# First attention: ACT applies the three norms and the scale and shift of the rotated queries, DVE makes their factors

## The chip, the core and the metric

The kernel runs on one core of a Trainium2 chip. The core has four computing engines, each with its own instruction queue: TensorE (PE, matrix products and transposes), VectorE (DVE), ScalarE (ACT) and GpSimd (POOL). SyncE (SP) issues most DMA transfers. Each engine executes its queue in order, and the engines wait for each other through semaphores. Time is device time in microseconds (us) of one launch.

## The reference

Two layers, each an attention and a mixture of experts over the same 4096 tokens (4 batches of 1024, width 128). Only the first attention concerns the change. Per batch:

```python
xn = _layernorm(x)                                  # "x" norm
z = _ln(xn, ln1_w, ln1_b)                           # "z" norm, scale and shift per channel
qk = _silu(z @ Wqk.T + bqk)                         # 32 channels
v = _silu(z @ Wv.T + bv)                            # 256 channels
heads = qk[..., None, :] * gamma + beta             # four heads of queries and keys
quad_q, lin_q, quad_k, lin_k = map(_rope, (heads[..., i, :] for i in range(4)))
quad_att = einsum("bgid,bgjd->bgij", qq, qkk) / 64 + bias    # in groups of 64 tokens
quad_out = einsum("bgij,bgje->bgie", relu(quad_att) ** 2, vg)
lin_out = einsum("bgnd,bde->bgne", lq, einsum("bgnd,bgne->bde", lk, vg) / n)
out = (_silu(z @ Wg.T + bg) * (quad_out + lin_out)) @ Wo.T + bo
x = x + _ln(out, ln2_w, ln2_b) + experts(xn)        # "y" norm
```

The rotation is `x*cos + swap(x)*sin`: the kernel computes the queries twice, as QA and, with the halves of the channels swapped, as QB.

## The kernel before, in words

The program is written by hand, engine by engine: what stands first in an engine's block is executed first, and each step waits for the semaphores named ahead of it. The first attention loops over the 4 batches of 1024 tokens: three passes of a hardware loop in which each engine works on batch b and, at the end, prepares batch b+1 (`more`), then a last pass. The time in which batch b ends and b+1 begins is called a hand-over here; there are three.

A norm works on 8 tiles of 128 tokens x 128 channels (`SB` = 8). `norm_stats` takes the statistics of each tile on DVE (ST, then mean and variance MV, then VE = variance + eps). ACT's `std` takes the root SD. `norm_apply` on DVE makes RS = 1/SD and applies (x - mean) * RS to the 8 tiles, one instruction each, at L583: XN from X (norm x), Z from XN (norm z), YT in place (norm y).

One batch runs like this:

- PE transposes XN into PA and Z into PB (`head`). ACT copies PA to XF (L937). DVE scales PB by ln1_w and ln1_b to ZF (L622), ACT copies ZF to ZTH (L941) in the reduced format that PE reads fast, DVE makes the remainder ZTL (L627).
- PE projects ZTH and ZTL, three products for each: QA into PB, QB into PC, V into PD and PA, the gates G into PB and PC (L321 to L323). PC first holds the routing scores of the experts. ACT reads them for SIG (a sigmoid, L955) and DVE for BI (L629, after SIG); PE's projection into PC waits for both.
- ACT takes QA and QB through Silu (L957, L959). DVE applies gamma and beta (L636, L638: `tensor_scalar` with two operands from columns of COLS), multiplies by COS and SIN (L640, L642) and adds (L645). SP copies rows of QA to QQ. DVE adds the bias to V (L648, L651).
- PE makes the transposes of the keys (L1165), the products in groups (L1171), KV (L1177) and the outputs (L1186, L1188). DVE picks the experts and gates the outputs (OG, L697). PE transposes the expert weights into PD, ACT copies them to CWT (L973), and PE multiplies OG by Wo into PD, L1200, which waits for CWT and both OG.
- DVE adds the bias to YT (L709) and takes the norm of y. POOL multiplies and adds ln2_w and ln2_b and adds YT to X (L491 to L495), then splits XF of the next batch into XTH and XTL (L504, L506). In the last batch DVE does the three steps of POOL's.

At a hand-over DVE's order is: OG of the first half; statistics and application of x for b+1; OG of the second half; statistics and application of z; YT, statistics of y; ZF; application of y; ZTL; BI. After the attention come the first experts (L748 to L768 on DVE), the second attention and the second experts, which the change leaves alone.

Of the kernel before, what the change touches and what calls it, by code (L numbers as in the profile page):

```python
# [7 lines left out]
ALU = mybir.AluOpType  # L8
ACT = mybir.ActivationFunctionType
# [4 lines left out]
P = 128  # L14
# [23 lines left out]
def build_program(nc, a, out):  # L38
# [3 lines left out]
    SB = N // P  # L42
# [38 lines left out]
    with ctx:  # L81
# [61 lines left out]
        SD = sb("keep", "SD", [P, SB])  # L143
        RS = sb("keep", "RS", [P, SB])


# [164 lines left out]
        def nth(n=0, c=0):  # L311

            return n + (c + 1)
# [249 lines left out]

        def norm_stats(e, pre, x_of, n):

            for s in range(SB):
                last = nc.vector.bn_stats(ST[:, s, :], x_of(s))
            last.then_inc(sem[pre + "_own"], 1)
            e.wait_ge(sem[pre + "_own"], nth(n * 3, 0))
# [4 lines left out]
            e.wait_ge(sem[pre + "_own"], nth(n * 3, 1))  # L574
            nc.vector.tensor_scalar(VE[:], MV[:, :, 1], EPS, None, ALU.add).then_inc(sem[pre + "_var"], 1)

        def norm_apply(e, pre, x_of, out_of, done, n):

            e.wait_ge(sem[pre + "_std"], nth(n))
            nc.vector.reciprocal(RS[:], SD[:]).then_inc(sem[pre + "_own"], 1)  # L580
            e.wait_ge(sem[pre + "_own"], nth(n * 3, 2))
            for s in range(SB):
                last = nc.vector.tensor_scalar(out_of(s), x_of(s), MV[:, s, 0:1], RS[:, s:s + 1],  # L583
                                               ALU.subtract, ALU.mult)
            last.then_inc(sem[done], 1)

        def x_sub(b, s):
            return X[:, bass.ds(b * SB + s, 1), :].rearrange("p s d -> p (s d)")

        @block.vector  # L590
        def _(dve):
# [18 lines left out]
            def x_apply(b):  # L610
                norm_apply(dve, "x", lambda s: x_sub(b, s), lambda s: XN[:, s, :], "xn", b)

# [4 lines left out]
            def z_apply(b):  # L617
                norm_apply(dve, "z", lambda s: XN[:, s, :], lambda s: Z[:, s, :], "z", b)

# [12 lines left out]
            def batch(b, more):  # L632


                dve.wait_ge(sem["qa"], nth(b))
                ts(QA[:], QA[:], COLS[:, 4:5], COLS[:, 5:6], ALU.mult, ALU.add).then_inc(sem["rope"], 1)  # L636
                dve.wait_ge(sem["qb"], nth(b))
                ts(QB[:], QB[:], COLS[:, 6:7], COLS[:, 7:8], ALU.mult, ALU.add).then_inc(sem["rope"], 1)  # L638
                dve.wait_ge(sem["rope"], nth(b * 4, 0))
                tt(QA[:], QA[:], COS[:], ALU.mult).then_inc(sem["rope"], 1)  # L640
                dve.wait_ge(sem["rope"], nth(b * 4, 1))
                tt(QB[:], QB[:], SIN[:], ALU.mult).then_inc(sem["rope"], 1)  # L642
                dve.wait_ge(sem["rope"], nth(b * 4, 2))
                dve.wait_ge(sem["rope"], nth(b * 4, 3))
                tt(QA[:], QA[:], QB[:], ALU.add).then_inc(sem["qr"], 1)  # L645
# [67 lines left out]
                if more:  # L713
                    turned_z(b + 1)
                norm_apply(dve, "y", lambda s: YT[:, s, :], lambda s: YT[:, s, :], "yn", b)
                if more:
# [72 lines left out]
            def e_stats(b):  # L789
                norm_stats(dve, "e", lambda s: x_sub(b, s), b)  # L790

# [133 lines left out]
        def _(act):  # L925
# [4 lines left out]
            def std(pre, b):  # L930
                act.wait_ge(sem[pre + "_var"], nth(b))
                fn(SD[:], VE[:], ACT.Sqrt).then_inc(sem[pre + "_std"], 1)

            def turned_x(b):
# [18 lines left out]
            def batch(b, more):  # L953
# [4 lines left out]
                act.wait_ge(sem["qs"], nth(b))  # L958
                fn(QB[:], PC[:], ACT.Silu, bias=COLS[:, 3:4]).then_inc(sem["qb"], 1)  # L959
                act.wait_ge(sem["vb1"], nth(b))  # L960
                fn(V[:, 0:4, :], V[:, 0:4, :], ACT.Silu).then_inc(sem["v1"], 1)
# [8 lines left out]
                if more:  # L970
                    std("x", b + 1)
                act.wait_ge(sem["cst"], nth(b))
                fn(CWT[:, bass.ds(b * N, N)], PD[0:E0, :], copy).then_inc(sem["cwt"], 1)  # L973
                if more:
                    std("z", b + 1)
                    turned_x(b + 1)
                if not more:
                    weights_high()
                std("y", b)
                if more:  # L980
                    high_z(b + 1)

            std("x", 0)
            std("z", 0)
            act.wait_ge(sem["c_in"], 16 * len(consts))
            turned_x(0)
# [124 lines left out]
        def _(pe):  # L1111
# [21 lines left out]
            def batch(b):  # L1133
# [21 lines left out]
                values(PA, 4, "v2p")  # L1155
                pe.wait_ge(sem["qa"], nth(b))
                project(PB, 2 * P + HV, "g0p")
                pe.wait_ge(sem["qb"], nth(b))
                project(PC, 3 * P + HV, "g1p")
# [309 lines left out]
```

## Time and profile before

| | us |
|---|---|
| median of 3 runs | 1704.59 |
| the runs | 1703.01, 1704.59, 1722.48 |
| the profiled execution | 1708.43 |
| its span, first to last instruction | 1706.6 |
| PE busy in the span | 1562.1 (92%) |
| DVE busy | 1408.3 (83%) |
| ACT busy | 1116.0 (65%) |
| POOL busy | 301.8 (18%) |

The span is shorter than the execution by 1.8 us, which lie before the first and after the last instruction. A busy share is a mean over stages with different limits; an engine that is full in one stage may wait in another.

### The profile page before, as it was taken

What the parts mean: (1) busy time and instruction counts of PE and PEld (TensorE: products, weight loads), DVE (VectorE), ACT (ScalarE), POOL (GpSimd) and SP (SyncE); (2) the same over time, 40 slices, a digit from 0 to 9 for tenths busy, and PEclk for the clock granted to TensorE, in tenths of its full rate; (3) what the DMA queues carried; (4) which work ended last, traced back from release to release, by engine and by line L of the source; (5) the groups of instructions that cost most, each with busy time, mean ns of one, the idle gap of its engine ahead of it and who ended that gap; (6) DMA issues with size and microseconds to landing.
All of it is one profiled execution on the core that took longest, in us unless ns stands there. A gap on an engine that the chain in (4) does not pass through costs nothing.

```text
span 1706.6 us, 34474 instructions
## 1 busy us (share of the span) xinstructions
PE 1562.1 (92%) x10042; PEld 956.4 (56%) x10042; DVE 1408.3 (83%) x2708; ACT 1116.0 (65%) x1458; POOL 301.8 (18%) x187
## 2 busy tenths in 40 slices
PE   3777669999999996699999999999999998999998
PEld 3555547877766765554444444444444336777776
DVE  5777779988888877689999999999999945666666
ACT  2222357877777774318888888888888885555565
POOL 0112300000000001140000000000000006777776
PEclk9787779999999997769999999999999999999999
DMA  9000037889998994731111111111111103233221
GB/s 297 10 9 3 9 96 158 170 165 167 167 164 171 168 162 147 269 107 40 40 39 39 39 38 38 39 44 38 38 38 38 40 15 95 77 87 86 80 85 51
DMA packets 98111, 152.02 MB, mean 89 GB/s; under 512 B 33856, under 2 KB 44424, under 8 KB 97160
## 3 DMA queue, kind: packets, MB, share of 16 engines
q1 hardware_dynamic: 88848, 134.67, 33.5%
q10 hardware_dynamic: 9216, 16.78, 3.3%
q8 instruction: 23, 0.38, 0.1%
q14 instruction: 24, 0.20, 0.0%
HBM read 134.22 MB, written 33.42 MB: 98 GB/s over the span
## 4 chain that ended last, share of the span: by engine, by line
PE 44%; DVE 13%; SPq 13%; issue 10%; ACT 2%; DMA 1%; DVEq 1%; POOL 0%; ACTq 0%; POOLq 0%
SPq L375 13%; DVE MX L862 10%; PE PD L1315 10%; PE PC L1330 7%; PE PD L1330 3%; PE PC L321 3%; PE PC L323 2%; PE PC L322 2%; PE PA L321 2%; PE PA L323 2%; PE PA L322 2%; PE PB L323 2%; PE PB L321 2%; PE PB L322 2%; PE PA L1299 2%
## 5 line engine op out<-in xcount | busy, mean ns | idle before, releaser
L862 DVE TENSOR_REDUCE MX<-PC 128x1 f32<-128x512 f32 x704 | 452.9, 683 | 10.7 <-PE PD L1330 5.7
L1048 ACT ACTIVATE EX<-PA 128x1024 f32<-128x1024 f32 x256 | 262.5, 1025 | 119.5 <-PE PA L1299 119.5
L1315 PE MATMUL PD<-EX,VA 128*32 128x256 f32 x4096 | 327.0, 391 | 2.5 <-ACT OSB L1053 0.7
L1330 PE MATMUL PC<-R,L 30*128 30x512 f32 x704 | 291.5, 508 | 6.2 <-ACT GTT L1040 2.0
L1048 ACT ACTIVATE EX<-PB 128x1024 f32<-128x1024 f32 x256 | 262.3, 1024 | 26.5 <-PE PB L1299 8.2
L560 POOL TENSOR_TENSOR HF<-AH,GB 128x512 f32<-128x512 f32 x128 | 209.6, 1640 | 147.8 <-DVE AH L905 147.6
L862 DVE TENSOR_REDUCE MX<-PD 128x1 f32<-128x512 f32 x320 | 219.0, 684 | 9.4 <-PE PD L1330 9.2
L768 DVE TENSOR_TENSOR HF<-SU,GB 128x512 f32<-128x512 f32 x256 | 176.9, 691 | 54.9 <-DMA GB<-gd 33.0
L1330 PEld LDWEIGHTS PC<-R,L 30*128 30x128 f32 x704 | 115.2, 186 | 152.7 <-DVE MX L862 123.2
L905 DVE SCALAR_TENSOR_TENSOR AH<-PB,COL,S 128x512 f32<-128x512 f32 x128 | 95.8, 749 | 121.0 <-ACT S L1092 113.1
L998 ACT ACTIVATE HH<-HF 128x512 fp32r<-128x512 f32 (+1 forms) x264 | 165.3, 626 | 38.2 <-DVE HF L768 35.5
L748 DVE TENSOR_TENSOR HL<-HF,HH 128x512 fp32r<-128x512 f32 (+1 forms) x264 | 180.6, 684 | 1.0 <-ACT HH L998 0.2
L1315 PEld LDWEIGHTS PD<-EX,VA 128*32 128x32 f32 x4096 | 80.7, 108 | 148.9 <-issue 86.6
L1330 PE MATMUL PD<-R,L 30*128 30x512 f32 x320 | 162.6, 508 | 0.1
L1299 PE MATMUL PB<-R,L 32*128 32x512 f32 x512 | 150.0, 471 | 0.0
L1299 PE MATMUL PA<-R,L 32*128 32x512 f32 x512 | 134.1, 476 | 0.0
L1011 ACT ACTIVATE SU<-PA 128x512 f32<-128x512 f32 x176 | 105.1, 598 | 43.6 <-PE PA L323 41.6
L321 PE MATMUL PC<-HH,WDH 128*128 128x512 f32 (+1 forms) x264 | 114.0, 432 | 19.2 <-DVE HL L748 11.4
L1074 ACT ACTIVATE HH<-HF 128x512 fp32r<-128x512 f32 x128 | 80.8, 632 | 75.3 <-POOL HF L560 74.4
L1092 ACT ACTIVATE S<-PA,COL 128x512 f32<-128x512 f32 x128 | 87.6, 685 | 44.0 <-PE PA L323 40.1
L530 POOL COPY VA<-V 128x256 f32 (+1 forms) x16 | 6.4, 402 | 577.7 <-PE PD L1315 577.6
L1330 PEld LDWEIGHTS PD<-R,L 30*128 30x128 f32 x320 | 59.3, 185 | 80.9 <-DVE MX L862 57.9
(238 smaller groups left out, 2736.8 us busy)
## 6 DMA issues: line engine op xcount, KB each, us to landing
GB<-gd SPq DMA_DIRECT2D x512, 128.0 KB, 6.3
GB<-gd ACTq DMA_DIRECT2D x64, 256.0 KB, 3.2
L<-lsc SPq DMA_DIRECT2D x16, 512.0 KB, 4.0
R<-rsc SPq DMA_DIRECT2D x16, 512.0 KB, 4.8
od<-OSB SPq DMA_DIRECT2D x32, 256.0 KB, 2.0
lsc<-phd SPq DMA_DIRECT2D x8, 512.0 KB, 4.6
rsc<-phd SPq DMA_DIRECT2D x8, 512.0 KB, 7.9
WUL_RAW<-in_w_up SPq DMA_DIRECT2D x1, 2080.0 KB, 10.2
```

What stands on the lines that cost most here:

```text
L321: nc.tensor.matmul(out, w[0], x[0], start=start, stop=False)
L375: sp.dma_start(GB[p % GBS][64 * i:64 * i + 64, :], gd[2 * p + i:2 * p + i + 1, bass.ds(n * TB, TB)].partition_broadcast(64)).then_inc(sem[ ...
L560: pool.tensor_tensor(HF1[p % 4][:], AH[p % 2][:], GB1[e % GBS1][:], ALU.mult).then_inc(sem["hf1"], 1)
L748: tt(HL[u % 3][0:M, :], HF[u % 3][0:M, :], HH[u % 3][0:M, :], ALU.subtract).then_inc(sem["lo"], 1)
L768: tt(HF[p % 3][:], SU[p % 2][:], GB[p % GBS][:], ALU.mult).then_inc(sem["hf"], 1)
L862: nc.vector.tensor_reduce(MX[gp][:, half, j, c4, h:h + 1], mb, AX.X, ALU.max).then_inc(sem["red"], 1)
L998: fn(HH[u % 3][0:M, :], HF[u % 3][0:M, :], copy).then_inc(sem["hi"], 1)
L1011: fn(SU[p % 2][0:M, :], bank(p % 3)[0:M, :], ACT.Silu).then_inc(sem["silu"], 1)
L1048: fn(EX1[(2 * k + pair) % 4][:], (PA, PB)[pair][:], ACT.Exp, scale=SCALE).then_inc(sem["exq"], 1)
L1299: last = mm((PA, PB)[pair][:, TB * jj:TB * jj + TB], L[par][rows, P * kc:P * kc + P], R[par][rows, TB * half:TB * half + TB], start=True, ...
L1315: last = mm(bank(7)[32 * j:32 * j + 32, q:q + TB // 2], VA[par][:, kc, j, :], EX1[(2 * k + j // 2) % 4][:, x:x + TB // 2], start=(kc == 0 ...
L1330: mm(mb, L[gp][32 * j:32 * j + MR, P * c:P * c + P], R[gp][32 * j:32 * j + MR, TB * h:TB * h + TB], start=True, stop=True).then_inc(sem["m ...
```

## The change

ACT now applies the three norms of the first attention, as x * RS + NM with both factors as columns of one value per partition; DVE only makes RS and NM = -mean * RS (`norm_factors`). ACT also applies gamma and beta to QA and QB, after both Silus; DVE's rotation begins with the product by COS. The norm of the second layer (`e_`) stays on DVE; what changes there is a count of semaphores.

```diff
+        NM = sb("keep", "NM", [P, SB])
...
+        def norm_factors(e, pre, n):
+
+            e.wait_ge(sem[pre + "_std"], nth(n))
+            nc.vector.reciprocal(RS[:], SD[:]).then_inc(sem[pre + "_own"], 1)
+            e.wait_ge(sem[pre + "_own"], nth(n * 4, 2))
+            nc.vector.scalar_tensor_tensor(out=NM[:], in0=MV[:, :, 0], scalar=-1.0, in1=RS[:],
+                                           op0=ALU.mult, op1=ALU.mult).then_inc(sem[pre + "_own"], 1)
...
             def x_apply(b):
-                norm_apply(dve, "x", lambda s: x_sub(b, s), lambda s: XN[:, s, :], "xn", b)
+                norm_factors(dve, "x", b)
...
             def z_apply(b):
-                norm_apply(dve, "z", lambda s: XN[:, s, :], lambda s: Z[:, s, :], "z", b)
+                norm_factors(dve, "z", b)
...
-                dve.wait_ge(sem["qa"], nth(b))
-                ts(QA[:], QA[:], COLS[:, 4:5], COLS[:, 5:6], ALU.mult, ALU.add).then_inc(sem["rope"], 1)
-                dve.wait_ge(sem["qb"], nth(b))
-                ts(QB[:], QB[:], COLS[:, 6:7], COLS[:, 7:8], ALU.mult, ALU.add).then_inc(sem["rope"], 1)
-                dve.wait_ge(sem["rope"], nth(b * 4, 0))
+                dve.wait_ge(sem["qa"], nth(b * 2, 1))
                 tt(QA[:], QA[:], COS[:], ALU.mult).then_inc(sem["rope"], 1)
-                dve.wait_ge(sem["rope"], nth(b * 4, 1))
+                dve.wait_ge(sem["qb"], nth(b * 2, 1))
                 tt(QB[:], QB[:], SIN[:], ALU.mult).then_inc(sem["rope"], 1)
...
-                norm_apply(dve, "y", lambda s: YT[:, s, :], lambda s: YT[:, s, :], "yn", b)
+                norm_factors(dve, "y", b)
...
+            def apply_norm(pre, x_of, out_of, done, b):
+                act.wait_ge(sem[pre + "_own"], nth(b * 4, 3))
+                for s in range(SB):
+                    last = fn(out_of(s), x_of(s), ACT.Identity, bias=NM[:, s:s + 1], scale=RS[:, s:s + 1])
+                last.then_inc(sem[done], 1)
...
                 fn(QB[:], PC[:], ACT.Silu, bias=COLS[:, 3:4]).then_inc(sem["qb"], 1)
+                act.wait_ge(sem["qa"], nth(b * 2, 0))
+                fn(QA[:], QA[:], ACT.Identity, bias=COLS[:, 5:6], scale=COLS[:, 4:5]).then_inc(sem["qa"], 1)
+                act.wait_ge(sem["qb"], nth(b * 2, 0))
+                fn(QB[:], QB[:], ACT.Identity, bias=COLS[:, 7:8], scale=COLS[:, 6:7]).then_inc(sem["qb"], 1)
...
                 if more:
                     std("x", b + 1)
+                    apply_x(b + 1)
                 act.wait_ge(sem["cst"], nth(b))
                 fn(CWT[:, bass.ds(b * N, N)], PD[0:E0, :], copy).then_inc(sem["cwt"], 1)
                 if more:
                     std("z", b + 1)
+                    apply_z(b + 1)
                     turned_x(b + 1)
                 if not more:
                     weights_high()
                 std("y", b)
                 if more:
                     high_z(b + 1)
+                apply_y(b)
```

How the order of work moves, at three places of a hand-over. ACT at the end of the loop, from the root of x on, in the kernel before:

```order
L932 ACTIVATE SD<-VE 128x8
L973 ISA
L973 ACTIVATE CWT<-PD 64x1024
L932 ACTIVATE SD<-VE 128x8
L937 ACTIVATE XF<-PA 128x1024
L932 ACTIVATE SD<-VE 128x8
L941 ACTIVATE ZTH<-ZF 128x1024
L988 REGISTER_ALU
L988 COMPARE_AND_BRANCH
```

The same place in the changed kernel, from the last of the eight applications of x on:

```order
L942 ACTIVATE XN<-X,NM,RS 128x128
L998 ISA
L998 ACTIVATE CWT<-PD 64x1024
L937 ACTIVATE SD<-VE 128x8
L942 ACTIVATE Z<-XN,NM,RS 128x128 x8
L957 ACTIVATE XF<-PA 128x1024
L937 ACTIVATE SD<-VE 128x8
L961 ACTIVATE ZTH<-ZF 128x1024
L940 ISA
L942 ACTIVATE YT<-YT,NM,RS 128x128 x8
L1017 REGISTER_ALU
L1017 COMPARE_AND_BRANCH
```

Eight applications stand ahead of CWT, eight ahead of XF, and eight behind ZTH, ahead of the branch to the next batch, which in both kernels begins with a table load and SIG.

DVE around the second OG, in the kernel before:

```order
L580 RECIPROCAL RS<-SD 128x8
L581 REGISTER_ALU
L583 TENSOR_SCALAR XN<-X,MV,RS 128x128 x8
L697 TENSOR_TENSOR OG<-PC,G 128x1024
L567 BN_STATS ST<-XN 128x6 x8
```

The same in the changed kernel:

```order
L591 RECIPROCAL RS<-SD 128x8
L592 REGISTER_ALU
L593 SCALAR_TENSOR_TENSOR NM<-MV,RS 128x8
L702 TENSOR_TENSOR OG<-PC,G 128x1024
L568 BN_STATS ST<-XN 128x6 x8
```

One instruction, NM, stands where eight stood ahead of OG.

DVE from the variance of y on, in the kernel before:

```order
L575 TENSOR_SCALAR VE<-MV 128x8
L622 TENSOR_SCALAR ZF<-PB,COLS 128x1024
L580 RECIPROCAL RS<-SD 128x8
L581 REGISTER_ALU
L583 TENSOR_SCALAR YT<-YT,MV,RS 128x128 x8
L627 TENSOR_TENSOR ZTL<-ZF,ZTH 128x1024
L629 TENSOR_TENSOR BI<-PC,EBB 128x512
```

The same in the changed kernel:

```order
L576 TENSOR_SCALAR VE<-MV 128x8
L631 TENSOR_SCALAR ZF<-PB,COLS 128x1024
L591 RECIPROCAL RS<-SD 128x8
L592 REGISTER_ALU
L593 SCALAR_TENSOR_TENSOR NM<-MV,RS 128x8
L636 TENSOR_TENSOR ZTL<-ZF,ZTH 128x1024
L638 TENSOR_TENSOR BI<-PC,EBB 128x512
```

ZTL follows NM instead of the eight applications of y.

## Rows read from the trace of the kernel before

**Rows 1.** Busy time by stretch: the first attention (stretch; length; busy us, instructions; clock; DMA).

```profile
0.00:231.00 231.00, 158.25 (x809) 119.86 (x809) 162.74 (x488) 65.22 (x74) 42.11 (x21) 0.84 0.20 63
```

**Rows 2.** Timeline of DVE: start, length, line, operation, out<-in [idle before <-releaser]; three stretches.

```profile
63.29 2.14 DVE L583 TENSOR_SCALAR XN<-X,MV,RS 128x128 f32 x8
65.35 1.22 DVE L697 TENSOR_TENSOR OG<-PC,G 128x1024 f32<-128x1024 f32 x1
...
75.80 1.34 DVE L622 TENSOR_SCALAR ZF<-PB,COLS 128x1024 f32<-128x1024 f32 x1
...
77.28 2.14 DVE L583 TENSOR_SCALAR YT<-YT,MV,RS 128x128 f32<-128x128 f32 x8
79.33 1.22 DVE L627 TENSOR_TENSOR ZTL<-ZF,ZTH 128x1024 fp32r<-128x1024 f32 x1
80.47 0.68 DVE L629 TENSOR_TENSOR BI<-PC,EBB 128x512 f32<-128x512 f32 x1
...
88.50 2.06 DVE L640 TENSOR_TENSOR QA<-QA,COS 128x1024 f32<-128x1024 f32 x1
90.48 3.40 DVE L642 TENSOR_TENSOR QB<-QB,SIN 128x1024 f32<-128x1024 f32 x1
93.91 1.23 DVE L645 TENSOR_TENSOR QA<-QA,QB 128x1024 f32<-128x1024 f32 x1
...
176.20 2.14 DVE L583 TENSOR_SCALAR Z<-XN,MV,RS 128x128 f32<-128x128 f32 x8
178.26 1.22 DVE L709 TENSOR_TENSOR YT<-PD,BOB 128x1024 f32<-128x1024 f32 x1
...
234.54 0.20 DVE L580 RECIPROCAL RS<-SD 128x8 f32<-128x8 f32 x1 [1.56 <-ACT SD L932]
```

**Rows 3.** Timeline of PE: batch 0, first hand-over, third hand-over.

```profile
44.78 3.78 PE L1171 MATMUL PD<-QQ,QA 32*128 32x128 f32 x16 [3.86 <-DMA QQ<-QA]
...
66.71 5.23 PE L1200 MATMUL PD<-WO,OG 128*128 128x128 f32 x32 [2.59 <-DVE OG L697]
...
83.39 0.63 PE L321 MATMUL PC<-ZTH,WZH 128*128 128x512 f32 x1
...
173.28 3.81 PE L1200 MATMUL PD<-WO,OG 128*128 128x128 f32 x32 [2.59 <-DVE OG L697]
```

**Rows 4.** Timeline of ACT: batch 0 and the hand-over to batch 1.

```profile
41.11 1.10 ACT L965 ACTIVATE G<-PB,COLS 128x1024 f32<-128x1024 f32 x1
42.11 1.11 ACT L967 ACTIVATE G<-PC,COLS 128x1024 f32<-128x1024 f32 x1
...
64.27 1.02 ACT L973 ACTIVATE CWT<-PD 64x1024 f32 x1 [1.25 <-PE PD L1193]
69.15 0.21 ACT L932 ACTIVATE SD<-VE 128x8 f32<-128x8 f32 x1 [3.87 <-DVE VE L575]
...
77.17 1.06 ACT L941 ACTIVATE ZTH<-ZF 128x1024 fp32r<-128x1024 f32 x1 [1.04 <-DVE ZF L622]
78.24 1.28 ACT L955 ACT_TABLE_LOAD   x1
79.54 0.60 ACT L955 ACTIVATE SIG<-PC 128x512 f32<-128x512 f32 x1
...
86.19 1.12 ACT L959 ACTIVATE QB<-PC,COLS 128x1024 f32<-128x1024 f32 x1 [1.44 <-PE PC L323]
```

**Rows 5.** Timeline of POOL: the cast before batch 0, two steps of the first hand-over.

```profile
22.02 1.04 POOL L504 CAST XTH<-XF 128x1024 f32 x1 [21.57 <-ACT XF L937]
...
82.86 2.37 POOL L493 TENSOR_TENSOR YT<-YT,L2B 128x1024 f32<-128x1024 f32 x1
...
89.71 3.08 POOL L506 TENSOR_TENSOR XTL<-XF,XTH 128x1024 f32 x1 [0.24 <-POOL XTH L504]
```

**Rows 6.** Busy time by stretch during L1200, first and third hand-over (PEclk: granted clock).

```profile
66.71:71.90 5.19, 5.19 (x34) 5.19 (x35) 4.56 (x26) 0.21 (x1) 0.00 (x0) 0.71 0.24 52
...
173.30:177.20 3.90, 3.90 (x35) 3.90 (x36) 3.40 (x22) 0.21 (x1) 0.00 (x0) 1.00 0.26 56
```

More of the change, by code:

```diff
@@ L562, in _, with norm_stats @@
                         heads_out(n)
-        def norm_stats(e, pre, x_of, n):
+        def norm_stats(e, pre, x_of, n, own=4):
             for s in range(SB):
@@ L568, in norm_stats @@
             last.then_inc(sem[pre + "_own"], 1)
-            e.wait_ge(sem[pre + "_own"], nth(n * 3, 0))
+            e.wait_ge(sem[pre + "_own"], nth(n * own, 0))
             e.sem_inc(sem["passed"], 1)
@@ L573, in norm_stats @@
             last.then_inc(sem[pre + "_own"], 1)
-            e.wait_ge(sem[pre + "_own"], nth(n * 3, 1))
+            e.wait_ge(sem[pre + "_own"], nth(n * own, 1))
             nc.vector.tensor_scalar(VE[:], MV[:, :, 1], EPS, None, ALU.add).then_inc(sem[pre + "_var"], 1)
@@ L632, in batch @@
             def batch(b, more):
-                dve.wait_ge(sem["qa"], nth(b))
-                ts(QA[:], QA[:], COLS[:, 4:5], COLS[:, 5:6], ALU.mult, ALU.add).then_inc(sem["rope"], 1)
-                dve.wait_ge(sem["qb"], nth(b))
-                ts(QB[:], QB[:], COLS[:, 6:7], COLS[:, 7:8], ALU.mult, ALU.add).then_inc(sem["rope"], 1)
-                dve.wait_ge(sem["rope"], nth(b * 4, 0))
+                dve.wait_ge(sem["qa"], nth(b * 2, 1))
                 tt(QA[:], QA[:], COS[:], ALU.mult).then_inc(sem["rope"], 1)
-                dve.wait_ge(sem["rope"], nth(b * 4, 1))
+                dve.wait_ge(sem["qb"], nth(b * 2, 1))
                 tt(QB[:], QB[:], SIN[:], ALU.mult).then_inc(sem["rope"], 1)
-                dve.wait_ge(sem["rope"], nth(b * 4, 2))
-                dve.wait_ge(sem["rope"], nth(b * 4, 3))
+                dve.wait_ge(sem["rope"], nth(b * 2, 0))
+                dve.wait_ge(sem["rope"], nth(b * 2, 1))
                 tt(QA[:], QA[:], QB[:], ALU.add).then_inc(sem["qr"], 1)
@@ L789, in e_stats @@
             def e_stats(b):
-                norm_stats(dve, "e", lambda s: x_sub(b, s), b)
+                norm_stats(dve, "e", lambda s: x_sub(b, s), b, 3)
             def e_apply(b):
@@ L932, in std, with apply_x, apply_z, apply_y @@
                 fn(SD[:], VE[:], ACT.Sqrt).then_inc(sem[pre + "_std"], 1)
+            def apply_norm(pre, x_of, out_of, done, b):
[3 more added lines that the diff above has]
+                last.then_inc(sem[done], 1)
+            def apply_x(b):
+                apply_norm("x", lambda s: x_sub(b, s), lambda s: XN[:, s, :], "xn", b)
+            def apply_z(b):
+                apply_norm("z", lambda s: XN[:, s, :], lambda s: Z[:, s, :], "z", b)
+            def apply_y(b):
+                apply_norm("y", lambda s: YT[:, s, :], lambda s: YT[:, s, :], "yn", b)
             def turned_x(b):
@@ L981, in batch @@
                     high_z(b + 1)
+                apply_y(b)
             std("x", 0)
+            apply_x(0)
             std("z", 0)
+            apply_z(0)
             act.wait_ge(sem["c_in"], 16 * len(consts))
@@ L1155, in batch @@
                 values(PA, 4, "v2p")
-                pe.wait_ge(sem["qa"], nth(b))
+                pe.wait_ge(sem["qa"], nth(b * 2, 0))
                 project(PB, 2 * P + HV, "g0p")
-                pe.wait_ge(sem["qb"], nth(b))
+                pe.wait_ge(sem["qb"], nth(b * 2, 0))
                 project(PC, 3 * P + HV, "g1p")
```

## The prediction

> **What bounds the kernel now.** I first cut the span in two with the view of busy time by stretch: the first attention fills about 231 of 1706.6 us [rows 1], and every line that changes lies there, so the change can move only this stage and then shift the rest. Inside it no engine is full (DVE 163 us, PE 158 us, ACT 65 us busy): what counts is the chain of waits from engine to engine. I read it in the timelines, engine by engine, at the hand-over from batch 0 to batch 1 (59 to 97 us), which comes three times.
>
> There the path runs as follows. DVE applies the norm of x (63.29 to 65.43) ahead of the second gating OG, which ends at 66.57, and PE's output product L1200 starts at 66.71 behind it [rows 2, 3]. L1200 also waits for ACT's copy CWT, since both use PD; CWT ended at 65.29, so it had 1.4 us to spare [rows 4]. From the product come the addition that makes YT, the statistics of y and ZF; ACT makes ZTH of it (77.17 to 78.23) [rows 4]. DVE has put the application of y (77.28 to 79.42) in front of ZTL, which therefore starts at 79.33, 1.1 us after ZTH is there [rows 2, 4]. ZTL lets the projections start. The second one, into PC, cannot start before BI has read PC, and BI needs ACT's SIG [rows 2 to 4]. QA and QB then pass Silu (QB ends at 87.31), and DVE turns them: QA*COS at 88.50, QB*SIN, and the sum, which ends at 95.14 [rows 2, 4]. QB*SIN takes 3.40 us although the sum, of the same size, takes 1.23. It ended 1.09 us after POOL's L506 (92.79): DVE stood still until POOL was through, and then needed its usual time [rows 2, 5]. So the turned queries end when POOL's row of work on the previous YT and the new XF lets them.
>
> **The price of one application on ACT.** The trace has no ACT instruction of 128x128 with two per-partition operands; I build it from rows. Without such operands 128x8 takes 0.21 us and 128x1024 takes 1.06, so 0.84 ns per column and 0.31 us at 128 columns [rows 4]. With the bias in a column, from PSUM, QB's Silu takes 1.12 and the two G 1.10 and 1.11; the equally long CWT, from PSUM without one, takes 1.02: 0.08 to 0.10 for one column operand, of which I take 0.09 [rows 4]. Back to back, G starts 1.00 us after G, which takes 1.10: an overlap of 0.10 [rows 4]. With a bias and a scale in columns, one application takes 0.31 + 0.18 = 0.49 and the next starts 0.39 later: eight take 7 x 0.39 + 0.49 = **3.22 us**. DVE needs 2.14 [rows 2]. Bounds: if the scale operand costs nothing more, 7 x 0.30 + 0.40 = 2.50; if both loads hide behind the preceding instruction, 7 x 0.21 + 0.31 = 1.78. I take 3.22, as the bias operand did not hide in the pair of G, the nearest row.
>
> [...]
>
> **Part by part, at the first hand-over.**
>
> *Norm of x.* DVE gets one small instruction in place of eight: NM, on 128x8, taken as the reciprocal's 0.20 [rows 2]. OG then ends near 64.75 instead of 66.57, which would free L1200 by 1.8 us. But ACT executes in order, and CWT now stands behind ACT's eight: they run from 63.53 to 66.75, CWT from 66.65 to 67.67, and L1200 starts at about 67.73. The cover CWT had is gone: **+1.02 us**.
>
> *Norm of z.* Its statistics wait for XN until 66.8, where DVE was free behind OG at 66.57; with NM (0.24) and the longer eight (1.08) Z comes some 1.6 us later than now. PE transposes it only behind L1200, itself a microsecond later, and its reader on DVE, ZF, stands at 75.80 behind all the statistics of y, 4 us after L1200's end [rows 2, 3]. That hides it: **0**; without that cover it would be 1.6 less L1200's 1.0, so 0.6. At the third hand-over L1200 took only 3.81, and the addition of YT waited at 178.26 for DVE's application of Z (176.20 to 178.34), not for PE [rows 2, 3]. That wait goes, and L1200's +1.02 ends at 178.15: there the shift is -0.1.
>
> *Norm of y.* ZTL no longer stands behind the eight: it starts after ZTH, **-1.07 us**. But the eight now stand on ACT between ZTH and the table load ahead of SIG (78.24) [rows 4]. That load, SIG and BI all move by 3.22 - 0.10 = 3.12: SIG ends at 83.26, BI (0.68) at about 84.0, and the projection into PC starts at 84.05 instead of 83.39 [rows 3]. The 1.07 is lost again: **+0.66** for QB. QA's Silu, behind the second table load, ends at 85.7, before QB's can start at 86.85, and costs nothing.
>
> *Scale and shift of the queries.* Two DVE instructions go. ACT gets two of 128x1024 with two column operands, 1.06 + 0.18 = 1.24 each, and both stand behind QB's Silu. QB's Silu ends at 87.97; QA is ready at 89.15 instead of 88.50 (+0.65). But POOL decides: its first step needs the normed YT, now at 81.35 instead of 79.42. Its three steps, 2.37 each when undisturbed, with gaps of 0.1 and 0.2 end at 88.8, its cast (1.04 undisturbed) at 89.9 [rows 5]. Then QA*COS runs to 91.0, L506 (as the three, 2.37) to 93.37, QB*SIN to 94.45, the sum to 95.7 instead of 95.14: **+0.55**, all told of the norm of y and the queries. What follows (V, the transposes, the products) hangs on this sum, and moves with it.
>
> At batch 0 the queries come 0.4 later, and that is hidden: PE's L1171 waits there for the copy of QA into QQ until 44.78, a DMA that sits behind the large loads [rows 3]. Before batch 0, DVE loses the eight of Z (-2.14) and waits for XN and two NM (+1.08 and twice 0.24): it comes 0.6 earlier to the constants, whose landing the rows do not fix. That is 0 to -0.6; I take 0, as PE, too, waits for them.
>
> *Last batch.* The reciprocal starts at 234.54, and DVE's eight, 2.14 as elsewhere, ended 2.38 later at 236.92 [rows 2]; ACT's, behind NM, end at about 238.2: **+1.3**, since scale, shift and the first expert products on DVE hang on it.
>
> **The sum.** Two hand-overs at 1.02 + 0.55 = 1.57, the third at -0.1 + 0.55 = 0.45, the end 1.3: 3.14 + 0.45 + 1.3 = 4.9 us. The profiled execution took 1708.43, so the same execution would take 1713.3. The median of the three runs is 1704.59, 3.8 below it; to that I add the 4.9: **1709.5 us**, slower by 0.3%.
>
> **Rivals.**
>
> *The column operands hide on ACT.* With a block of B, x shifts by B - 2.20 (L1200 through CWT), the y norm and the queries by B - 2.67, the end by B - 1.92. For B = 2.50 the first two hand-overs give +0.13 each, the third -1.0 and the end +0.6: -0.1 in all, so no change, 1704.5. For 1.78 they give -1.3, -1.3, -2.4 and -0.1: -5.1, 1699.5. I centre it at -3, 1701.6. For it: DVE's eight, with two column operands too, run with 0.26 from one to the next. Against it: the two G. The change is faster if the block is below about 2.5 us.
>
> [...]
>
> *Slower by more than 2%.* This needs 34 us, and one mechanism could come near: if ACT's table that holds Sqrt or Silu did not hold the plain scaling, each change would be a table load of 1.28 us [rows 4]. Some six a hand-over make 23 us over three; it decides only from nine a hand-over. The order shows the same table loads before and after, none ahead of the new instructions: nearly excluded.
>
> *The change does not do what it says:* excluded by the order, where DVE's eight are gone and ACT's stand in place.
>
> **How the numbers follow.** The forecast has 0.60, the hidden operands 0.20, the clock 0.17, table loads 0.01, the rest 0.02. The range takes in the clock's 1712.4 and half of the rival below, with the 3 to 4 us by which runs of this kernel lie apart: 1701 to 1716. A measurement tells about 2% (34 us) from no change, and all cases but the table loads lie within: faster 0.01, within 0.98, slower 0.01.
>
> **What would show it.** In the profile after: eight XN on ACT with a start-to-start near 0.39 (0.30 or 0.21 for the rival); CWT right behind them, and L1200 released by CWT, not by OG; ZTL right behind ZTH; PE idle before the projection into PC, released by BI; POOL's first step near 2 us later after the statistics of y; QB*SIN still long beside L506. I am wrong if ACT's eight take 2.5 us or less, if the projection into PC does not wait, or if DVE gets its three products between POOL's steps, which would take about 1 us from each batch.

## The result, and the profile after

The changed kernel takes **1858.37 us** in the median (1807.52 to 1894.82, 4 runs) against 1704.03 of the kernel before (4 runs). The ratio is **1.0653, interval 1.0524 to 1.0781**: slower by 6.5%, where 0.3% was forecast. The ratio is formed of fast runs alone (1807.52 and 1833.99 us of the changed kernel; the other two had a granted clock of 0.83 and 0.82, these two 0.88 and 0.86), while the medians, here and below, take in all runs. The profiled execution took 1833.99 us, its span is 1832.2.

In the stage that the change rewrites, the first hand-over waits as forecast. Busy time by stretch, the first attention, in the changed kernel (columns as in [rows 1]):

```profile
0.00:231.00 231.00, 158.54 (x791) 120.20 (x792) 129.06 (x398) 105.76 (x166) 37.36 (x21) 0.82 0.20 62
```

DVE gave up 34 us of work, ACT took 41. Timeline of ACT at the first hand-over:

```profile
62.88 3.18 ACT L942 ACTIVATE XN<-X,NM,RS 128x128 f32 x8 [0.58 <-DVE NM L593]
66.09 1.02 ACT L998 ACTIVATE CWT<-PD 64x1024 f32 x1
...
78.62 1.06 ACT L961 ACTIVATE ZTH<-ZF 128x1024 fp32r<-128x1024 f32 x1 [1.04 <-DVE ZF L631]
79.58 3.17 ACT L942 ACTIVATE YT<-YT,NM,RS 128x128 f32<-128x128 f32 x8
82.78 1.28 ACT L975 ACT_TABLE_LOAD   x1
84.07 0.60 ACT L975 ACTIVATE SIG<-PC 128x512 f32<-128x512 f32 x1
...
89.42 1.23 ACT L981 ACTIVATE QA<-QA,COLS 128x1024 f32<-128x1024 f32 x1
```

PE in the same hand-over, and L1229 (L1200 before) at the third:

```profile
67.16 6.25 PE L1229 MATMUL PD<-WO,OG 128*128 128x128 f32 x32 [3.77 <-ACT CWT L998]
...
85.44 0.80 PE L322 MATMUL PC<-ZTH,WZH 128*128 128x512 f32 x1 [1.46 <-DVE BI L638]
...
176.76 5.47 PE L1229 MATMUL PD<-WO,OG 128*128 128x128 f32 x32 [3.76 <-ACT CWT L998]
```

DVE there, and at the end of the last batch:

```profile
62.57 0.17 DVE L593 SCALAR_TENSOR_TENSOR NM<-MV,RS 128x8 f32<-128x8 f32 x1
62.66 1.23 DVE L702 TENSOR_TENSOR OG<-PC,G 128x1024 f32<-128x1024 f32 x1
...
77.25 1.34 DVE L631 TENSOR_SCALAR ZF<-PB,COLS 128x1024 f32<-128x1024 f32 x1
...
79.71 1.23 DVE L636 TENSOR_TENSOR ZTL<-ZF,ZTH 128x1024 fp32r<-128x1024 f32 x1 [0.81 <-ACT ZTH L961]
...
92.25 3.41 DVE L647 TENSOR_TENSOR QB<-QB,SIN 128x1024 f32<-128x1024 f32 x1
95.89 1.22 DVE L650 TENSOR_TENSOR QA<-QA,QB 128x1024 f32<-128x1024 f32 x1 [0.23 <-DVE QB L647]
...
245.07 1.29 DVE L773 TENSOR_TENSOR HF<-SU,GB 128x512 f32<-128x512 f32 x2
```

The first HF of the experts on DVE starts at 245.07; in the kernel before it starts at 240.62:

```profile
240.62 1.28 DVE L768 TENSOR_TENSOR HF<-SU,GB 128x512 f32<-128x512 f32 x2
```

Between these two executions the whole first attention costs 4.45 us. The other 121 us are lost elsewhere. Two stretches of the second attention, a stage without one changed line, in the kernel before:

```profile
750.00:1000.00 250.00, 248.84 (x2296) 104.21 (x2296) 238.70 (x416) 199.56 (x201) 2.01 (x5) 0.98 0.12 39
1000.00:1330.00 330.00, 328.32 (x3120) 134.04 (x3123) 325.14 (x566) 272.48 (x276) 3.22 (x8) 1.00 0.11 40
```

and in the changed kernel:

```profile
750.00:1000.00 250.00, 246.53 (x2004) 96.31 (x2007) 213.26 (x367) 174.05 (x176) 2.01 (x5) 0.84 0.11 38
1000.00:1330.00 330.00, 323.42 (x2592) 117.79 (x2585) 274.90 (x471) 226.36 (x228) 2.41 (x6) 0.80 0.09 31
```

In the same time PE does 292 and 528 products fewer, and the granted clock is 0.84 and 0.80 instead of 0.98 and 1.00. That loop is one hardware loop with a fixed length: by its branches on DVE every pass takes 81.7 or 81.8 us before; after, the first six take 84.7, 107.5, 87.1, 119.1, 94.9 and 120.0, together 122.9 us more.

What differs there is in the DMA queues. From 850 to 1330 us, packets, MB and share; the kernel before has one queue only:

```profile
q1 hardware_dynamic: 8016, 18.36, 11.1%
```

The changed kernel has a second one, which carries instructions:

```profile
q1 hardware_dynamic: 6625, 15.16, 9.2%
q14 instruction: 23, 0.19, 0.1%
```

Each of these is a transfer of 8192 bytes in the trace, five to a pass; I take them for DVE's, since they come and go with DVE's code in the trials below (none, or 21 to 27 of them from 850 to 1330 us). The first pass, DVE and then PE (the branch of DVE's loop is at 845.0; DVE's last row is a second stall, from the second pass, whose branch is at 929.7):

```profile
844.90 1.28 DVE L867 TENSOR_REDUCE MX<-PC 128x1 f32<-128x512 f32 x2
848.00 0.69 DVE L867 TENSOR_REDUCE MX<-PD 128x1 f32<-128x512 f32 x1 [1.82 <-PE PC L1359]
...
938.80 0.69 DVE L867 TENSOR_REDUCE MX<-PC 128x1 f32<-128x512 f32 x1 [1.27 <-PE PD L1359]
```

```profile
846.93 0.50 PE L1359 MATMUL PC<-R,L 30*128 30x512 f32 x1
848.75 0.50 PE L1359 MATMUL PD<-R,L 30*128 30x512 f32 x1 [1.32 <-DVE MX L867]
...
851.34 0.79 PE L1359 MATMUL PD<-R,L 30*128 30x512 f32 x1
```

DVE stands still at its branch for 1.8 us. The row names PE's product as the releaser, but the product that this reduction reads had been done for over a microsecond (started at 845.92, 0.50 long), while an instruction transfer ran from 846.1 to 846.8: I read the stall as a wait for instructions. PE then idles 1.32 us for DVE, and its products of 0.50 us take 0.79 soon after, at a granted clock of 0.62 from 850 to 852 us and 0.53 from 852 to 854.

How many instructions (words, below) a transfer holds can be counted in the traces. DVE executes 282 in each pass. In the changed kernel the first three transfers of a pass start within 22 instructions of the branch, the fourth 128 to 135 instructions behind the third, and the fifth 121 to 124 behind the fourth, 7 or 8 ahead of the next branch. So 8192 bytes go with some 128 words of DVE. For PE, in the kernel before, the seven transfers of 16384 bytes from 759.4 to 830.2 us start 253 instructions apart in the mean (226 to 283). I estimate from both counts units of 128 words for DVE and of 256 for PE, 64 bytes a word.

**Theory A**, formed from this: the change makes DVE's program shorter (1448 words before, 1401 after, 47 less), so the loop of the second attention lies elsewhere in it. The transfer just ahead of the branch marks, as an estimate, the point where the loop's last words enter one more unit: the loop of 282 words begins some 108 words into a unit and reaches over four. In the kernel before, 47 words further on, it began some 27 words into one and reached over three, and no instruction transfer lies between 850 and 1330 us. By the theory the loop over four units is not kept by the engine, and from that follow the five transfers in each pass, DVE's stall of 1.82 us, PE's idle 1.32 us and the clock of 0.62. This is a guess for the trials below to test. **Theory B:** it is the work that moved to ACT (its longer program, or the changed timing) that unsettles the later stage.

### The profile page after: what moved, and what is told of

The parts are those of the page before. It is cut to its first block, busy times and chain, and to the rows that moved or that the text cites. A ratio compares the mean times of both kernels' runs of the same rounds, so it can differ in the third digit from the quotient of the medians.

```text
span 1832.2 us, 34519 instructions
## 1 busy us (share of the span) xinstructions
PE 1679.6 (92%) x10042; PEld 975.2 (53%) x10042; DVE 1386.4 (76%) x2616; ACT 1162.8 (63%) x1562; POOL 296.9 (16%) x187
## 4 chain that ended last, share of the span: by engine, by line
PE 53%; DVE 11%; issue 8%; SPq 8%; DMA 3%; ACT 2%; DVEq 0%; POOL 0%; ACTq 0%; POOLq 0%
PE PD L1344 14%; DVE MX L867 8%; PE PC L1359 8%; SPq L376 8%; PE PD L1359 4%; PE PC L322 3%; PE PC L323 3%; PE PC L324 3%; PE PA L322 2%; PE PA L324 2%; PE PA L323 2%; DMA GB<-gd 2%; PE PA L1328 2%; PE PB L322 2%; PE PB L324 2%
## 5 line engine op out<-in xcount | busy, mean ns | idle before, releaser
L1344 PE MATMUL PD<-EX,VA 128*32 128x256 f32 x4096 | 393.1, 462 | 2.5 <-ACT OSB L1082 0.7
L1359 PE MATMUL PC<-R,L 30*128 30x512 f32 x704 | 328.7, 594 | 5.9 <-ACT GTT L1069 2.0
L1077 ACT ACTIVATE EX<-PB 128x1024 f32<-128x1024 f32 x256 | 262.0, 1023 | 84.6 <-PE PB L1328 71.8
L1359 PEld LDWEIGHTS PC<-R,L 30*128 30x128 f32 x704 | 125.6, 215 | 187.8 <-DVE MX L867 157.7
L1359 PE MATMUL PD<-R,L 30*128 30x512 f32 x320 | 190.8, 596 | 9.1 <-DVE MX L867 9.1
L1344 PEld LDWEIGHTS PD<-EX,VA 128*32 128x32 f32 x4096 | 87.3, 117 | 187.1 <-issue 137.2
L1328 PE MATMUL PB<-R,L 32*128 32x512 f32 x512 | 180.2, 552 | 0.0
L1328 PE MATMUL PA<-R,L 32*128 32x512 f32 x512 | 168.6, 556 | 0.0
L1359 PEld LDWEIGHTS PD<-R,L 30*128 30x128 f32 x320 | 69.0, 215 | 113.4 <-DVE MX L867 92.2
```

Source lines behind the costliest of these rows:

```text
L1077: fn(EX1[(2 * k + pair) % 4][:], (PA, PB)[pair][:], ACT.Exp, scale=SCALE).then_inc(sem["exq"], 1)
L1328: last = mm((PA, PB)[pair][:, TB * jj:TB * jj + TB], L[par][rows, P * kc:P * kc + P], R[par][rows, TB * half:TB * half + TB], start=True, ...
L1344: last = mm(bank(7)[32 * j:32 * j + 32, q:q + TB // 2], VA[par][:, kc, j, :], EX1[(2 * k + j // 2) % 4][:, x:x + TB // 2], start=(kc == 0 ...
L1359: mm(mb, L[gp][32 * j:32 * j + MR, P * c:P * c + P], R[gp][32 * j:32 * j + MR, TB * h:TB * h + TB], start=True, stop=True).then_inc(sem["m ...
```

## The experiments

**Shifting code, nothing else.** Four kernels, run together. The first is the changed kernel with 47 empty words (semaphore increments nobody waits for), which put DVE's loop back; the second does the opposite to the kernel before, 81 words, which put its loop where the change has it modulo 128; the third gives ACT's program in the kernel before the length that the change gives it (63 words, with `act` for `dve`).

```diff
+            for _ in range(47):
+                dve.sem_inc(sem["passed"], 1)
```

> The changed kernel with 47 semaphore increments put at the start of DVE's program, where DVE waits some 5 us for the first load. They bring every DVE instruction behind the first attention back to the place in the program that it had before the change (DVE's program is 1448 instruction words long again, 1401 in the changed kernel); the work of the change, its timing and ACT's longer program (1115 words, 1052 before) all stay. Theory A, the place of DVE's code (the loop of the second attention no longer stays loaded, so that each pass waits some 2.8 us at its start for instructions, and PE loses its clock in the wait): the instruction transfers inside that loop go from 5 a pass to none, PE's granted clock there is 1.00 again, and the time is 1704 to 1710 us, the change's own +1 to +5 remaining. Theory B, ACT's code or the change's timing throws the second attention off: nothing comes back, 1805 us or more.

> The kernel before, with 81 semaphore increments at the start of DVE's program: no work is changed, DVE's later code stands 81 words further on, which with instruction transfers of 128 words is the same place within a transfer as 47 words less, as in the changed kernel. Theory A: the kernel before becomes slow too, with 5 instruction transfers a pass of the second attention's loop and a wait of some 2.8 us at its start, 1780 to 1900 us. Theory B: 1703 to 1706 us.

> The kernel before, with 63 semaphore increments at the start of ACT's program: ACT's later code stands where it stands in the changed kernel, DVE's stays. Theory A (DVE's code): no change, 1703 to 1706 us, no instruction transfers in the passes of the second attention's loop. Rival: it is ACT's loop that no longer stays loaded: 1780 us or more.

The fourth gives DVE in the kernel before a stall without any fetching, three fills of a tile of its own in each pass:

```diff
+                for k in range(3):
+                    nc.vector.memset(IDLE[:, k, :], 0.0)
```

> The kernel before, with three writes of zeros (128x1024, some 0.9 us each, to a place nothing else uses) at the end of each of the 7 passes of DVE's loop in the second attention: a stall of DVE of about 2.7 us a pass, with no instruction transfers. It tells what the wait itself costs. If only the wait counts: 7 x 2.7 = 19 us, 1723 us, and PE's granted clock stays at 1.00. If a wait of this length lets PE's clock fall and the falling costs the rest, as I think: 1750 to 1900 us with long stretches at 0.50, as in the changed kernel.

Measured: the changed kernel with 47 words **1707.11 us, ratio 1.0009 (0.9985 to 1.0033)**; the kernel before with 81 words **1844.51, 1.0838 (1.0775 to 1.0901)**; with 63 words on ACT 1702.89, 0.9993 (0.9963 to 1.0023); with the fills **1865.23, 1.0894 (1.0832 to 1.0956)**. In the first, no instruction transfer is left from 850 to 1330 us and the passes take 81.7 to 81.8 us; the second has 21:

```profile
q14 instruction: 21, 0.17, 0.1%
```

So the place of DVE's code alone makes the whole loss and undoes it, and theory B falls: all that moved to ACT is still there in the first kernel. The fourth has no transfer. There DVE fills for some 3 us, PE idles 2.58, and the clock goes to 0.50:

```profile
842.93 0.79 PE L1333 MATMUL PD<-R,L 30*128 30x512 f32 x1 [2.58 <-DVE MX L863]
```

A stall of that size costs 9% here without any fetching; fetching is only what makes it in the changed kernel.

**The parts of the change, and the exact place.** One kernel has the queries' part alone on the kernel before (5 words shorter), one has the norms' part alone (45 shorter), two are the changed kernel with 24 and 12 words of padding, written as the 47 are. The queries' part on the kernel before (the norms' part leaves just these lines as they were, and takes all others of the change):

```diff
-                ts(QA[:], QA[:], COLS[:, 4:5], COLS[:, 5:6], ALU.mult, ALU.add).then_inc(sem["rope"], 1)
...
-                ts(QB[:], QB[:], COLS[:, 6:7], COLS[:, 7:8], ALU.mult, ALU.add).then_inc(sem["rope"], 1)
...
+                fn(QA[:], QA[:], ACT.Identity, bias=COLS[:, 5:6], scale=COLS[:, 4:5]).then_inc(sem["qa"], 1)
...
+                fn(QB[:], QB[:], ACT.Identity, bias=COLS[:, 7:8], scale=COLS[:, 6:7]).then_inc(sem["qb"], 1)
```

> The kernel before with one part of the change alone: scale and shift of the turned queries on ACT, all norms still applied by DVE. DVE's program is 5 words of 64 bytes shorter than before (the whole change makes it 47 shorter). By theory A (where DVE's second-attention loop lies in its code decides whether its instructions are fetched anew in each pass) the loop still lies within three units of 128 words: no instruction transfers of DVE between 850 and 1330 us, passes of 81.8 us, clock 0.95, 1702 to 1707 us. By the rival that the moved work on ACT itself upsets PE's clock later, half of the loss should show: some 1780 us.

> The other part alone: ACT applies the three norms, DVE still scales and shifts the queries. DVE's program is 45 words shorter than before. Theory A: the loop reaches into a fourth unit of 128 words, so some 20 instruction transfers of DVE lie between 850 and 1330 us, each pass has a stall of 2 to 3 us, the clock falls to about 0.86, and the time is 1800 to 1900 us. The rival: the loss is shared between the two parts, some 1780 us, and does not go with instruction transfers.

> The changed kernel with 24 words of padding (semaphore increments) at the start of DVE's program, half of the 47 that the change took away. Theory A in its exact form: from the places of the transfers, the loop of 282 words starts about 20 words ahead of a boundary of 128 words in the changed kernel, so 24 words push its start over that boundary and it lies in three units again: no transfers between 850 and 1330 us, 1704 to 1712 us. If only the old place or the old length would do, 24 words leave it in the slow form, 1800 to 1900 us, or half way, near 1780.

> The changed kernel with 12 words of padding at the start of DVE's program, half of the 24 that cured it. Theory A: the loop starts about 20 words ahead of a boundary of 128 words in the changed kernel, so 12 words still leave its start ahead of that boundary, it reaches into four units, and the transfers, the stall and the clock's fall are all there: some 20 transfers of DVE between 850 and 1330 us, 1800 to 1900 us. If the loss fell off gradually with the length of the code, 12 words would give something between, near 1770 us.

| kernel | words of DVE against before | start in the unit, by theory A | q14 from 850 to 1330 us | clock 750 to 1000, 1000 to 1330 | us | ratio |
|---|---|---|---|---|---|---|
| changed | -47 | 108 | 23 | 0.84, 0.80 | 1858.37 | 1.0653 (1.0524 to 1.0781) |
| norms alone | -45 | 110 | 22 | 0.84, 0.64 | 1830.35 | 1.0700 (1.0645 to 1.0755) |
| 12 words | -35 | 120 | 24 | 0.83, 0.90 | 1836.71 | 1.0744 (1.0667 to 1.0821) |
| 24 words | -23 | 4 | 0 | 0.97, 1.00 | 1709.34 | 1.0014 (0.9989 to 1.0038) |
| queries alone | -5 | 22 | 0 | 0.99, 1.00 | 1702.84 | 0.9981 (0.9968 to 0.9993) |

There is nothing in between: 12 words leave the loss, 24 cure it, and which part of the change is in the kernel matters only through its length. The last transfer of a pass moves as the words do: it starts 7 or 8 instructions ahead of the branch in the changed kernel, 9 or 10 with the norms alone (2 words more), 19 or 20 with 12 words. The runs alone, slow with 35 words less and fast with 23 less, put the loop's old start between 23 and 34 words into a unit, and the 27 fits. In the kernel with 12 words the second stall of a pass is even longer, 4.83 us ("issue": the engine waited for nothing that the profile shows):

```profile
850.60 0.69 DVE L869 TENSOR_REDUCE MX<-PC 128x1 f32<-128x512 f32 x1 [4.83 <-issue]
```

**Is PE's idle time the link to the clock?** The next kernels keep the changed kernel's DVE code and give PE products of zero weights to do while DVE stalls: ten in the first.

```diff
                         products(g, k, par, part)
+                        if kind == "body" and par == 0 and k == 0 and part == 1:
+                            for n in range(10):
+                                mm(bank(7), ZERO[:], XTH[:, 0:TB], start=False, stop=False)
```

> The changed kernel with ten more matrix products of zero weights on PE in each pass of the second attention's loop (they stand behind the first products of the pass, where PE waits for DVE's late reduction, and add zeros to a bank that nobody reads at that time, so no value of the output changes). DVE's code stays where the change put it. If it is PE's idle time in DVE's stall that lets the clock fall, the transfers (some 20 between 850 and 1330 us) stay, the clock stays near 1.00, and the time is about 1704 plus six times the stall of 2.8 us plus the change's own 2 us: 1720 to 1735 us. If the fetching itself, or another wait later in the pass, brings the clock down, it stays at 1800 to 1900 us.

1776.61 us, ratio 1.0422 (1.0395 to 1.0449): neither. The reason is in PE's rows: its own loop, 20 words longer (1780), now has instruction transfers in every pass, too, 8 to 10 of 16384 bytes (the kernel before has none there), and PE waits 3.54 to 4.89 us at its branch:

```profile
q8 instruction: 47, 0.77, 0.7%
```

```profile
849.94 0.79 PE L1330 MATMUL PA<-R,L 32*128 32x512 f32 x2 [3.54 <-issue]
...
853.42 3.22 PE L1381 MATMUL PD<-XTH,ZERO 128*128 128x512 f32 x10
856.57 0.50 PE L1361 MATMUL PC<-R,L 30*128 30x512 f32 x1
```

Behind the ten the products take 0.50 us again, the clock is 0.98 to 1.00 in the rest of every pass, and no pass lasts longer than 92.3 us. But with a stall of PE's own in it the trial does not decide. The repetition has five products in place of ten, and 245 words at the start of PE's program, so that the longer loop lies in as few units as before.

```diff
+            for _ in range(245):
+                pe.sem_inc(sem["passed"], 1)
```

> The trial with zero products again (five instead of ten, adding zeros to a bank that nobody reads then, DVE's code left where the change put it), now with 245 words of padding at the start of PE's program, so that PE's own loop, which they made longer, lies in as few units of 256 words as before. The trial with ten left its answer open, since PE's loop of 1780 words was itself fetched anew in every pass (8 transfers of 16384 bytes, PE idle for 3.5 to 4.7 us at its branch). Theory A with idle PE as the link: no transfers of PE in the loop, those of DVE stay, DVE's stall stays at 2 to 3 us in each pass, the clock stays at 1.00, passes of 84 to 86 us, 1715 to 1740 us. If the clock falls for another reason than PE's idle time, 1780 to 1900 us. If PE's instructions are still fetched, passes near 90 us and 1765 to 1780 us.

1801.3 us in the median (1759.11 to 1810.7, 4 runs): by the total, idle time would not be the link. But some 16 us of it lie at the start: the 245 words hold PE's first product back to 40.01 us, where the changed kernel has it at 17.80, and the first HF comes at 261.14 instead of 245.07. The passes tell more. The five cover the stall at the branch, but DVE has a second one 6 us later in the pass, which they don't cover. PE in the first two passes at that place:

```profile
863.08 0.50 PE L1363 MATMUL PC<-R,L 30*128 30x512 f32 x1 [0.50 <-DVE MX L869]
...
939.78 1.42 PE L1383 MATMUL PD<-XTH,ZERO 128*128 128x512 f32 x5
...
947.72 0.50 PE L1363 MATMUL PC<-R,L 30*128 30x512 f32 x1 [1.07 <-DVE MX L869]
947.81 0.49 PE L1332 MATMUL PA<-R,L 32*128 32x512 f32 x2
948.23 1.04 PE L1348 MATMUL PD<-EX,VA 128*32 128x256 f32 x8
949.20 0.79 PE L1363 MATMUL PD<-R,L 30*128 30x512 f32 x1
```

The clock by stretch around the second:

```profile
945.00:946.00 1.00, 1.00 (x16) 0.46 (x12) 0.70 (x2) 0.96 (x2) 0.00 (x0) 1.00 0.02 8
946.00:947.00 1.00, 0.66 (x7) 0.18 (x1) 0.03 (x1) 0.75 (x1) 0.00 (x0) 1.00 0.00 0
947.00:948.00 1.00, 0.28 (x3) 0.27 (x3) 1.00 (x2) 0.00 (x0) 0.00 (x0) 1.00 0.03 8
948.00:949.00 1.00, 1.00 (x11) 0.17 (x8) 1.00 (x3) 0.58 (x1) 0.00 (x0) 0.67 0.00 0
949.00:950.00 1.00, 1.00 (x12) 0.37 (x12) 0.64 (x2) 0.44 (x1) 0.00 (x0) 0.50 0.00 0
```

Of the six passes, PE idled 1.07, 1.10 and 1.48 us there in three, and in each the clock was at 0.50 within some 2 us; these take 128.8, 95.8 and 96.1 us. In the other three no idle time of PE exceeds 0.50, the clock is 1.00 to the end of the pass once the five products are through, and they take 84.4, 84.6 and 83.7. So within this execution the long passes are those in which DVE's stall reached PE, and the instruction transfers alone, which all six passes have, did not lower the clock. The expectation failed in that five products were not enough. The link holds in one direction. In the six passes of the kernel before no idle time of PE exceeds 0.5 us and the clock stays at 1.00; in the slow kernels every fall in this loop comes in an idle time of 0.8 us or more, or soon behind one. But not every such idle time brings a fall. In the third pass of the kernel before with 81 words PE idled 1.47 and 1.01 us, yet the clock stayed at 1.00 to the end of the pass, which took 84.7 us:

```profile
1043.49 0.50 PE L1332 MATMUL PD<-R,L 30*128 30x512 f32 x1 [1.47 <-DVE MX L864]
```

```profile
1044.00:1050.00 6.00, 4.99 (x50) 2.12 (x48) 4.77 (x9) 4.10 (x4) 0.00 (x0) 1.00 0.14 52
```

This also splits the loss: a pass with the stalls alone is 1.9 to 2.9 us longer than 81.8, at most some 17 us for six; the rest of the 122.9, over 100 us, is, by this estimate, the lower clock.

**Does the rule hold for PE's own code?** The kernel before with 128 words at the start of PE's program, written as the 245 are, and nothing else.

> The kernel before with 128 words of padding at the start of PE's program; nothing else is changed, DVE's program included. If the rule of DVE holds for PE with units of 256 words, PE's loop of 1760 words, which fills nearly seven units and lies in seven now, reaches into an eighth: some 7 or 8 transfers of 16384 bytes for PE in each pass, PE idle for 3 to 5 us at its branch, the clock falls, and the time is 1760 to 1900 us, slower than before although no instruction of the loop differs. If the rule is one of DVE alone: no transfers in the loop, 1702 to 1710 us.

**1818.93 us, 1.0671 (1.0609 to 1.0733)**: it does. From 850 to 1330 us there are 41 transfers of 16384 bytes, and PE idles at its branch:

```profile
q8 instruction: 41, 0.67, 0.6%
```

```profile
840.54 0.79 PE L1301 MATMUL PA<-R,L 32*128 32x512 f32 x2 [3.42 <-issue]
```

**A term of the prediction:** CWT put back ahead of ACT's eight, on the changed kernel with 24 words.

```diff
                 if more:
                     std("x", b + 1)
-                    apply_x(b + 1)
                 act.wait_ge(sem["cst"], nth(b))
                 fn(CWT[:, bass.ds(b * N, N)], PD[0:E0, :], copy).then_inc(sem["cwt"], 1)
                 if more:
+                    apply_x(b + 1)
                     std("z", b + 1)
```

> The changed kernel with the 24 words of padding, and on ACT the copy CWT put back ahead of the eight applications of x. It tests a term of the prediction: CWT behind the eight, +1.02 us a hand-over. If the term is right, the output product L1200 is released at about 65.4 us by CWT or OG, 1.7 us earlier than in the changed kernel, each hand-over is 1 to 1.7 us shorter, and the first expert loop of DVE starts 2 to 5 us earlier than the 344.7 of the trial with 24 words alone: 1702 to 1708 us. The rival: the statistics of z, which now wait for XN until 68.5 us, hold up the rest of DVE's row, and nothing is gained.

1709.2 us, 1.0019 (0.9992 to 1.0046): nothing gained over the 24 words alone. L1231 (L1200) does come 3.3 us earlier, at 64.61 instead of 67.88, and takes 3.84 us instead of 6.57, at a granted clock of 1.00 instead of 0.56. But XN, and with it Z, is now late, PE's transposes of Z wait for ACT, and ZF for them:

```profile
74.27 1.97 PE L1157 MATMUL PB<-IDN,Z 128*128 128x128 f32 x8 [4.94 <-ACT Z L944]
```

```profile
76.27 1.34 DVE L633 TENSOR_SCALAR ZF<-PB,COLS 128x1024 f32<-128x1024 f32 x1 [1.45 <-PE PB L1157]
```

ZF starts 2.0 us earlier than with the 24 words alone (78.30) and 0.3 earlier than with the 47 (76.56). The first branch of the experts' loop on DVE comes at 343.6 against 344.7 and 341.3: the rival is right, the norm of z takes over. By its ratio, the fastest kernel of all is the one with the queries' part alone, 0.2% below the kernel before.

## Why the prediction was wrong

**The step that failed** is the first: every line that changes lies in the first attention, "so the change can move only this stage and then shift the rest". A change of instructions also moves the code behind it in the program: in the second attention, without one changed line, six passes took 122.9 us more, and 47 empty words on DVE took the loss back (ratio 1.0009). None of the cases that the forecast weighed lay in a stage that keeps its lines; the only one that foresaw a loss above 2%, table loads, was of the wrong kind. The chance of 0.01 for slower and the upper end of 1716 went with that step.

**The sum for the first attention came out near, 4.45 us against 4.9, in part by luck.** The terms that the forecast added up measure 4.8 together: 1.16 and 0.51 at the first hand-over, 1.15 and 0.49 at the second, 0.28 for the queries at the third, 1.24 at the end. Beside them stand changes that the sum left out and that nearly cancel. L1200 took 2.7 us longer (1.02, 0.03 and 1.66 at the three hand-overs), at a lower clock at the first and third (0.59 and 0.69, before 0.71 and 1.00); batch 0 came 0.7 earlier; and the batches between the hand-overs took 2.4 less, above all because the product KV ran faster, from 6.38 to 4.96 us in batch 1 and from 6.11 to 5.45 in batch 3. Batch 1, before and after:

```profile
101.68 6.38 PE L1177 MATMUL PA<-V,LK 128*32 128x256 f32 x16
```

```profile
103.65 4.96 PE L1206 MATMUL PA<-V,LK 128*32 128x256 f32 x16
```

How far these cancel differs from one execution to the next: in the traces with 63 words on ACT, with the fills and with 128 words on PE, which leave the first attention as it was, the first HF starts at 238.92 to 239.05, some 6 us ahead of the 245.07.

Without the fetching, the whole change costs +0.09% (-0.15 to +0.33) with 47 words and +0.14% (-0.11 to +0.38) with 24; the forecast +0.29% lies in both intervals, as does no change. By its terms:

- *Eight applications on ACT*: 3.18 us against 3.22; one takes 0.48. The scale column does not hide, the 1.78 and 2.50 of the rival are out.
- *Norm of x*: CWT stands right behind the eight, and L1200 waits for it, as forecast. The hand-over came 0.71 us earlier than before (reciprocal at 62.34, before 63.05), so a release at 67.16 instead of 66.71 means 1.16 later, forecast 1.02.
- *The clock* had a chance of 0.17 in the forecast and its 1712.4 us in the range, an estimate that no run shows as such; it stayed out of the sum. What the runs show in its place: L1200 took 6.25 us where it took 5.23 at the first hand-over, and 5.47 where it took 3.81 at the third [rows 3]. The granted clock there was 0.59 and 0.69, before 0.71 and 1.00 [rows 6]. At the first hand-over YT's addition moves by 1.46 us (71.98 to 73.44): 0.71 less by the earlier arrival, 1.16 more by the release, 1.02 more by the clock. At the third it comes 10.33 us behind the reciprocal of x (171.94 to 182.27), before 8.64 (169.62 to 178.26): +1.69 where the sum had -0.1. KV did not get slower: in batch 3 it took 5.45 us, before 6.11.
- *Norm of z*: 0 at the first hand-over, as forecast, as long as L1200 is late. The trial with CWT ahead shows how thin that cover is.
- *Norm of y and queries*: ZTL stands right behind ZTH (78.62 + 1.06, 79.71). From ZTH to the projection into PC, released by BI, it takes 6.82 us, before 6.22 [rows 3, 4]: +0.60 against +0.66. From YT's addition to the end of the queries' sum it takes 23.67 us (73.44 to 97.11), before 23.16: +0.51 against +0.55. QB*SIN is long, 3.41 us, as forecast. POOL's second step comes 2.4 us later (85.27) than before [rows 5].
- *Last batch*: from the reciprocal to the next step on DVE 3.66 us (237.75 to 241.41), before 2.42: +1.24 against +1.3.

## What to carry to other kernels

The place of a hardware loop in its engine's program can be a hidden constraint on every edit ahead of it; here it was worth 6.5 to 8.4% of the whole time. Count the loop's words, and see over how many units it reaches before and after. When a stage slows down that no edit touched, look first whether the DMA queues show instruction transfers in its loop (here 23 where there were none); an "idle" that names a releaser that was long done, as the 1.82 us at DVE's branch, is the same hint. A few empty instructions ahead of the loop settled it here in one run. This loop, with PE busy for 328.32 and DVE for 325.14 of 330 us, had no slack for a stall: some 3 us at DVE in each pass cost 20 a pass in the mean, once the clock went.

## What the runs showed of the hardware

- *Where a loop lay in its engine's program decided whether its instructions were transferred again in each pass.* DVE, transfers of 8192 bytes: a loop of 282 words had none from 850 to 1330 us where, by theory A's count, it reached over three units of 128 words (the kernel before, the queries alone, the changed kernel with 24 and with 47 words), and 21 to 27, five a pass, where it reached over four (the changed kernel, also with 12 words and with the zero products, the norms alone, and the kernel before with 81 words). PE, transfers of 16384 bytes: its loop of 1760 words had none in the kernel before, 9 a pass with 128 words ahead of it (41 from 850 to 1330 us), and 8 to 10 when it was 20 words longer (47). With 245 words ahead of the loop with five products it had none again. The stall was 1.7 to 2.3 us at DVE's branch where PE did not stall at its own, with a second one of up to 4.9 later in the pass, and 3.2 to 4.9 at PE's branch. That the engine waits there for the instructions is my reading of these rows; how much code an engine keeps was not measured beyond these loops.
- *The clock fell in or right behind short idle times of PE*: 1.07 to 1.48 us in the trial with five products, 1.32 in the changed kernel, 2.58 with the fills. It did not always fall: not behind 1.47 us in one pass of the kernel before with 81 words, and not in L1200 behind 2.59 us at the third hand-over of the kernel before [rows 3, 6]. Why it fell in one case and not in the other, and how long it then stayed down, from some 4 us (850 to 854, changed kernel) to some 120 (949 to 1070, five products), with PE busy nearly all the while, is not explained by these runs and stays open. Behind the ten zero products it was up again at once: 1.00 from 857 to 935 us.
